# Conditioned experts: the first sequence's h by halves, and the second sequence's statistics moved among the first units

## What was changed

Four things are changed. For the first sequence, VectorE makes its half of h (`h_all`) itself and subtracts at once, and ScalarE makes the other half; before, ScalarE made both halves of `h_all`. TensorE takes units 0 to 2 through all three passes before unit 3; before, each pass went over units 0 to 3. The second sequence's token rstd, its normalised tiles, its transposes (now after the first product of unit 6) and its statistics, scale and h come later, among units 0 to 7. GpSimd takes the first half of expert 2's weights ahead of the second half of expert 1's, and the combine transpose moves from unit 16 to unit 17.

```diff
-STATS_AT = 0
-TIME_AT = 1
-TIME_RSTD_AT = 2
-ROOT_AT = 2
-AFFINE_AT = 3
-HIGH_AT = 4
-H_AT = 5
+STATS_AT = 2
+TIME_AT = 3
+TIME_RSTD_AT = 4
+ROOT_AT = 4
+AFFINE_AT = 5
+HIGH_AT = 6
+H_AT = 7
+TURN_AT = 6
-COMBINE_T_AT = 16
+COMBINE_T_AT = 17
+def low_done(e, half):
+    return {(2, 0): 4, (1, 1): 5}.get((e, half), 2 * e + half + 1)
...
 # GpSimd
             split_low(1, 0)
+            pool.wait_ge(w_loaded[2], 16)
+            copy_high(2, 0)
+            split_low(2, 0)
             pool.wait_ge(xn_by_dve, B * TT)
             copy_high(1, 1)
             split_low(1, 1)
-            split_expert(2)
+            copy_high(2, 1)
+            split_low(2, 1)
...
 # ScalarE
             affine_half(h_hi[:, 0, 1], 1, h_hi_ready)
-            act.wait_ge(h_hi_ready, H_READY[0])
-            affine_half(h_all[:, 0, 0], 0, h_ready)
             affine_half(h_all[:, 0, 1], 1, h_ready)
-            seed_ln(1)
-            seed_exp(1)
             split_high(1, 0)
...
                 hidden(u)
+                if u == 0:
+                    seed_ln(1)
+                    seed_exp(1)
...
 # VectorE
             affine_of(h_hi[:, 0, 0], xn_t[0][:, 0, :], 0, h_hi_ready)
+            affine_of(h_all[:, 0, 0], xn_t[0][:, 0, :], 0, h_ready)
+            split_h()
             n = token_stats(1, range(TT))
             token_variances(1, n)
-            split_h()
-            token_rstd(1)
-            normalise(1)
...
                 split_unit(u)
-                if u == STATS_AT:
+                if u == 0:
+                    token_rstd(1)
+                    normalise(1, (0, 1))
+                elif u == 1:
+                    normalise(1, (2, 3))
+                elif u == STATS_AT:
                     time_stats(1)
...
 # TensorE
-            first_high_passes()
-            for u in range(PREFILL):
-                low_pass(u)
+            first_passes(range(PREFILL - 1))
+            first_passes((PREFILL - 1,))
             fifth_unit()
-            transpose_tokens(1, range(TT))
             second_product(0)
             for u in range(PREFILL + 1, UNITS):
                 high_passes(u)
                 low_pass(u)
-                if u == LOGITS_AT:
+                if u == TURN_AT:
+                    transpose_tokens(1, range(TT))
+                elif u == LOGITS_AT:
                     logits()
```

More of the change, by code:

```diff
@@ L396, in split_low @@
                 elif e < 2:
-                    pool.wait_ge(w_hi_by_pool, e + 1)
+                    pool.wait_ge(w_hi_by_pool, 2 * e + 1)
+                elif (e, half) == (2, 0):
+                    pool.wait_ge(w_hi_by_pool, 2)
                 else:
@@ L710, in token_rstd, with normalise @@
                                                ALU.add, ALU.mult).then_inc(tok_rstd, 1)
-            def normalise(b):
+            def normalise(b, tiles):
                 dve.wait_ge(tok_rstd, b + 1)
-                for t in range(TT):
+                for t in tiles:
                     nc.vector.tensor_scalar(xn_tok[:, b * TT + t, :], x_tok[:, b * TT + t, :],
@@ L805, in _ @@
             token_rstd(0)
-            normalise(0)
+            normalise(0, range(TT))
             time_stats(0)
@@ L1045, in high_passes @@
                 if u % FC == 0 and (u < UE or u >= UP and b == 0):
-                    pe.wait_ge(w_lo_ready, 2 * e + 1)
+                    pe.wait_ge(w_lo_ready, low_done(e, 0))
                 pe.wait_ge(lo_ready, u - NZ + 1 if u > AHEAD_TO else u - NZ)
@@ L1053, in high_passes, with first_passes @@
                 mm(z, w_lo[e][:, cols], h_hi[:, b], False, False)
-            def first_high_passes():
-                pe.wait_ge(w_hi_by_pool, 1)
-                pe.wait_ge(h_hi_ready, H_READY[0])
-                for u in range(PREFILL):
+            def first_passes(units):
+                for u in units:
                     if u == 1:
@@ L1065, in first_high_passes @@
                 pe.wait_ge(w_lo_ready, 1)
-                for u in range(PREFILL):
+                for u in units:
                     mm(z_ps[u][:, :], w_lo[0][:, u * P:(u + 1) * P], h_hi[:, 0], False, False)
+                for u in units:
+                    low_pass(u)
             def low_pass(u):
@@ L1092, in second_product @@
                     if g < FIRST or g >= GP and b == 0:
-                        pe.wait_ge(w_lo_ready, 2 * e + 2)
+                        pe.wait_ge(w_lo_ready, low_done(e, 1))
                     if g > NO:
@@ L1154, in combine_transpose @@
                     .then_inc(combine_t_ps, 1)
-            first_high_passes()
-            for u in range(PREFILL):
-                low_pass(u)
+            pe.wait_ge(w_hi_by_pool, 1)
+            pe.wait_ge(h_hi_ready, H_READY[0])
+            first_passes(range(PREFILL - 1))
+            first_passes((PREFILL - 1,))
             fifth_unit()
-            transpose_tokens(1, range(TT))
             second_product(0)
```

## The program it belongs to

```python
# x: (2, 512, 128); eight experts, hidden width 512, two of them chosen per token
h = layernorm(x) * ln_g + ln_b                   # over the 128 features
h_norm = (h - h.mean(1)) * rsqrt(h.var(1) + 1e-8)  # over the 512 tokens
gamma, beta = small_mlp(subj_emb[subject_ids])
gamma = softplus(gamma) + 1e-8
h = h_norm * gamma + beta
probs = softmax(h @ router_w); gates, idx = top_k(probs, 2)   # normalised to combine
hid = relu(h @ exp_w1[e] + exp_b1[e])            # for every expert
y = sum_e combine[:, e] * (hid @ exp_w2[e] + exp_b2[e])
x = x + y
out = rotate(x, theta, phi)                      # pairs of every four features
```

## The kernel as it stood

| what | value |
|---|---|
| median of three runs | 105.96 us (105.89 to 108.97) |
| profiled execution | 106.14 us, span 104.3 us |
| TensorE matmul busy | 100.2 us (96% of the span) |
| VectorE / ScalarE / GpSimd busy | 80.9 / 81.3 / 73.8 us |
| share of TensorE in the chain that ended last | 85% |
| granted TensorE clock, mean | 0.998 |
| starts of three 512-column matmuls in a row | 33.38, 33.60, 33.83 us |

### Profiler output for the unedited kernel

The page is one execution under the profiler, slowest core; times in us unless marked ns, Lnnn a source line. Parts: engine busy times, 40 slices in busy tenths (PEclk is TensorE's granted clock), DMA queues, the critical chain, the costliest instruction groups (busy, mean ns, idle before and its releaser), DMA issues.

```text
span 104.3 us, 1602 instructions
## 1 busy us (share of the span) xinstructions
PE 100.2 (96%) x456; PEld 78.9 (76%) x456; DVE 80.9 (78%) x181; ACT 81.3 (78%) x146; POOL 73.8 (71%) x111
## 2 busy tenths in 40 slices
PE   6999899999999999999999999999999999999990
PEld 2354767888887788888888888888888888888980
DVE  1689999998699958987918894959687759979950
ACT  4137899999799889999799969796969699983231
POOL 6879369949600863999789999798998999804310
PEclk9999999999999999999999999999999999999999
DMA  2898999100000038999400000000000000200003
GB/s 76 224 350 241 415 419 366 60 6 0 3 0 0 13 100 257 273 406 423 157 3 0 0 0 3 0 0 0 6 0 0 0 0 0 101 3 0 0 0 101
DMA packets 4232, 10.44 MB, mean 100 GB/s; under 512 B 576, under 2 KB 1408, under 8 KB 4224
## 3 DMA queue, kind: packets, MB, share of 16 engines
q1 hardware_dynamic: 3968, 10.22, 27.6%
q10 hardware_dynamic: 192, 0.13, 0.4%
q0 software_dynamic: 64, 0.00, 0.4%
HBM read 9.80 MB, written 0.56 MB: 99 GB/s over the span
## 4 chain that ended last, share of the span: by engine, by line
PE 85%; DVE 9%; issue 2%; ACT 1%; DVEq 0%
PE z_ps L994 44%; PE o_all L994 41%; DVE hid_lo L884 2%; PE o_all L997 1%; DVE red L828 1%; DVE t_stats L723 1%; DVE mask L831 1%; DVE logits_sb L838 1%; ACT h_hi L573 1%; DVE pick L831 0%; DVE logits_t L836 0%; ACT out_sb L666 0%; ACT out_sb L668 0%; DVE combine L872 0%; DVE t_s L739 0%
## 5 line engine op out<-in xcount | busy, mean ns | idle before, releaser
L884 DVE TENSOR_TENSOR hid_lo<-z_ps,hid_hi 128x512 fp32r<-128x512 f32 x59 | 40.2, 688 | 12.8 <-ACT z_ps L628 12.1
L626 ACT ACTIVATE hid_hi<-z_ps,packed 128x512 fp32r<-128x512 f32 x52 | 36.4, 700 | 8.8 <-PE z_ps L994 5.5
L628 ACT ACTIVATE z_ps<-z_ps,packed 128x512 f32<-128x512 f32 x59 | 39.2, 667 | 0.7
L994 PE MATMUL z_ps<-h_hi,w_hi 128*128 128x512 f32 x63 | 24.2, 392 | 0.4 <-ACT h_hi L573 0.4
L994 PE MATMUL z_ps<-h_hi,w_lo 128*128 128x512 f32 x63 | 24.1, 389 | 0.0
L994 PE MATMUL z_ps<-h_lo,w_hi 128*128 128x512 f32 x63 | 24.1, 389 | 0.0
L994 PE MATMUL o_all<-hid_lo,w_hi 128*128 128x512 f32 x60 | 23.5, 392 | 0.0
L994 PE MATMUL o_all<-hid_hi,w_hi 128*128 128x512 f32 x60 | 23.4, 391 | 0.0
L994 PE MATMUL o_all<-hid_hi,w_lo 128*128 128x512 f32 x60 | 23.3, 389 | 0.0
L400 POOL TENSOR_TENSOR w_lo<-w_raw,w_hi 128x512 fp32r<-128x512 f32 x16 | 20.7, 1291 | 3.0 <-ACT w_hi L606 1.8
L487 POOL TENSOR_TENSOR y_sum<-y_sum,weighted 128x512 f32<-128x512 f32 x14 | 18.1, 1294 | 5.9 <-DVE weighted L896 2.6
(11 more groups left out here) (167 smaller groups left out, 100.8 us busy)
## 6 DMA issues: line engine op xcount, KB each, us to landing
w_raw<-exp_w_dram SPq DMA_DIRECT2D x8, 512.0 KB, 10.2
combine_all<-combine_dram SPq DMA_DIRECT2D x5, 512.0 KB, 8.7
combine_all<-combine_dram SPq DMA_DIRECT2D x6, 256.0 KB, 4.9
y_sum<-x_features_dram SPq DMA_DIRECT2D x1, 512.0 KB, 9.3
x_tok<-x_tokens_dram SPq DMA_DIRECT2D x2, 128.0 KB, 2.3
x_tok<-x_tokens_dram SPq DMA_DIRECT2D x1, 256.0 KB, 5.2
out_dram<-out_sb SPq DMA_DIRECT2D x1, 256.0 KB, 2.0
packed<-params_dram SPq DMA_DIRECT2D x1, 248.0 KB, 4.3
```

The source lines that it names most:

```text
L626: nc.scalar.activation(hid_hi[u % NH][:, :], z_of(u), ACT.Relu, bias=bias)\
L628: nc.scalar.activation(z_of(u), z_of(u), ACT.Relu, bias=bias)\
L884: nc.vector.tensor_tensor(hid_lo[u % NH][:, :], hid, hid_hi[u % NH][:, :].bitcast(F32), ALU.subtract).then_inc(lo_ready, 1)
L994: return nc.tensor.matmul(o, l, r, start=start, stop=stop)
```

## Expected

The prediction took TensorE's own stream as the bound, so only gaps closed or opened move the time. It summed +0.6 - 0.25 + 0.1, so 105.96 becomes 106.4 us, range 105.5 to 107.1.

## Measured

Slower: a run takes 3.2% more time than it did.

The changed kernel took 109.71 us (median of 6 runs) beside 106.06 us for the kernel before, a ratio of 1.0317 with a 95% interval of 1.0272 to 1.0362. That is 3.3 us slower, where 106.4 us had been forecast. Disturbed executions are left out of every ratio here, though not out of the medians.

A forecast was written before the change was run, and what follows sets the result against it.

The forecast's parts named there:

- The first half: At the combine transpose, one unit later: its wait on TensorE goes and about 0.25 us come back.
- The second half: Around unit 23: combine rows reach VectorE over a microsecond later, which may cost up to 0.3 us.
- The wait at the logits: Ahead of the logits: second sequence's low part ends near 26.2 us, TensorE, ready at about 25.2, waits a microsecond.
- The early gain: Among the first units: 0.2 to 0.4 us of some 0.6 us lost in gaps come back.
- the freedom of VectorE: At the first units: ScalarE starts sooner and VectorE splits unit 0 ahead of the second sequence's tiles.
- +0.6: At the logits: they begin 0.6 us later than in the kernel before.
- -0.25: At the combine transpose: about 0.25 us come back as its wait goes.
- term for the combine rows: Around unit 23: late combine rows may cost up to 0.3 us, entered in the sum as +0.1.

## Afterwards

### Why the prediction was wrong

**The main cause is the combine transpose, moved from unit 16 to 17, and what waits for its product.** The prediction booked it as a gain: the 0.25 us that TensorE waits ahead of the transpose would come back, and the rows of combine weights being over a microsecond late might cost up to 0.3 us near unit 23, of which 0.1 went into the sum. The first half was right (0.20 us came back when the kernel before was given this move alone). The second half is the step that failed. That same run was 1.1 us slower than the kernel before (107.43 us, ratio 1.0105, 1.0069 to 1.0141). The changed kernel with the transpose put back to unit 16 had a ratio of 1.0137 where the changed kernel has 1.0317. By these times the move costs 1.9 us of the 3.3 us within the whole change, but that size rests on two executions, and the two profiles show 1.0 us of it behind the first matmul. So 1.0 to 1.1 us are shown twice; that the move costs more beside the other changes is not.

**How it costs that.** The combine weights go through HBM (1.79 us to be written, 3.10 us until the first row is back), VectorE weighs the first group, GpSimd sums it, and behind those sums GpSimd makes the arguments of two sines for which ScalarE stops. The kernel before had no slack there: arguments ready at 52.94 us, used at 52.97 us. With the transpose later, VectorE waited 1.5 us for the first row, and ScalarE 1.2 us at the sines. In the profiles with the transpose at unit 17 TensorE lost 0.4 to 1.0 us at unit 23, where an accumulator had not been weighed yet, and 0.8 us at the sines. With the sines four units later the 0.8 us were gone from there, but the kernel was only some 0.5 us faster, with overlapping intervals: GpSimd's sums were still late, VectorE waited 2.30 us for one of them near 90 us, and 0.5 us were lost at that place. The prediction priced only unit 23, and too low; the wait at the sines it put at nothing, as it looked no further than the first consumer.

**The wait at the logits was right.** The prediction had the second sequence's statistics from about 17.8 us, the low part of its h from 24.9 to 26.2 us, and a wait of a microsecond for TensorE. In the profile of the changed kernel with the transpose at unit 16 the statistics start at 17.86 us, the low part runs from 24.98 to 26.26 us, and TensorE loses 1.08 - 0.23 = 0.85 us ahead of the logits. With the second sequence's statistics and h one unit earlier that loss is gone, and the kernel took 108.61 us, about 1.2 us less than the changed one.

**The early gain did not come.** The prediction gave back 0.2 to 0.4 us of the gaps among the first units. From the first 512-column matmul to the last ahead of the logits, the kernel before takes 14.68 us. With the changed order and the clock at its upper level, the profile with the transpose at unit 16 shows 14.77 us and the one with later sines 15.55 us. The step that failed is the freedom of VectorE: the operations that make each token's reciprocal standard deviation can now fall beside GpSimd's subtraction for expert 2's weights, and they stand until that ends (with later sines 1.17 us for four columns where 0.15 is usual, and TensorE then waits 1.05 us for unit 1's low part; with the transpose at unit 16 only 0.38 us). With GpSimd held back until the first two tiles were normalised, the operations took 0.15 to 0.17 us, and that stretch 14.60 us. That kernel took 108.77 us, 0.8 us less than the changed one, with intervals that just overlap; but it lost 0.65 us elsewhere, ahead of the combine transpose, so how much of the 0.8 us is due to the freed operations is not shown. How much is lost seems to depend on when expert 1's weights land, since that sets GpSimd's timing: its subtraction for them began at 11.46 us in the profile with 14.77 us and at 12.60 us in the one with 15.55 us. This may be why the changed kernel's executions spread over 1 us; it was not tried.

The Trainium skill bears on this in "SBUF — State Buffer", section "Who interferes with whom": a VectorE instruction with two SBUF inputs contends with a GpSimd instruction that reads SBUF, a `tensor_scalar` may in a two-port mode, and whoever comes second is blocked in full until the first ends. By that rule the stands should end with GpSimd's instruction, and the traces agree: VectorE's operations ended at 15.84 us beside 15.82 us, and at 13.92 us beside 13.90 us.

**The sum.** The prediction had +0.6 (logits, net of the early gain), -0.25 and +0.1. By the traces: +0.9 at the logits, -0.1 to -0.2 at the transpose, +0.4 to +1.0 at unit 23, +0.8 at the sines, and +0.1 to +0.9 among the first units. That is 2.0 to 3.5 us; the measured 3.3 us lie inside, near the upper end. Its term for the combine rows, +0.1, was mis-sized most: it measured +1.2 to +1.8. How often the upper values hold was not measured. The one profile taken of the changed kernel shows 2.4 us of this and 1.5 us of a late start, from a late parameter load and a lower clock, which no other profile has; how much of that is in the median is open.

**What stays open.** With the transpose back at unit 16 and the second sequence's statistics and h one unit earlier the kernel still took 107.41 us (ratio 1.0120). Its trace has all its surplus, 0.84 us, from the logits to the combine transpose and at it, where VectorE's routing steps and GpSimd's subtractions meet: one step took 1.09 us where 0.22 is usual, and the transpose waited 0.30 us longer than in the kernel before. The same step took 1.09 us in the kernel in which GpSimd was held back and in the one with the statistics and h earlier alone. A kernel with that collision taken away was not run.

### What to carry to other kernels

When a piece of work is moved later to close a gap on the busiest engine, follow what it produces to the last consumer, through DMA and every engine on the way, and write down the slack at each; here 0.03 us of slack at ScalarE's sines let 1.2 us of lateness through, and 0.8 us of it reached TensorE. A wait ahead of a producer, here 0.5 us of TensorE's time at the transpose, can be cheap if three other engines queue for what it makes. And a short VectorE operation is not short if a long GpSimd operation on SBUF runs beside it: place it by GpSimd's timeline, not by its own length.

### What was not expected of the hardware

- A four-column VectorE operation took 0.89 or 1.17 us instead of 0.15 to 0.17 us, and a 64-column one 1.09 instead of 0.22 us, each ending within 0.1 us of GpSimd's subtraction from SBUF. The recorded length contains the stand, so the profile calls the engine busy and shows no wait. The kernel before has it too: its four tiles take 2.00 us there, against 1.12 us for the same four in the changed kernel with the chain one unit earlier.
- In one execution 0.9 us of delay at a parameter load was followed by a granted clock of 0.58 over 9.5 to 13.4 us (partly the lower level, 1.2 GHz), where the kernel before has 1.00 over the same stretch; together they put the first 512-column matmul 1.49 us later. TensorE was busy 0.35 of the 0.80 us up to 7.3 us, in the kernel before all of them. The Trainium skill, "TensorE: Matmul & The Clock Gate", section "What's actually happening", treats this clock as something that TensorE's activity earns; whether that short stand was the reason can't be told from one trace.
